# Attention: value products of a slot in one visit, and another order of the score products in a pair of units

**Trace summary.** How to read it: one execution, slowest core, us unless ns; L and a number is a source line. 1 busy time by engine, 2 the same in 40 slices (tenths; PEclk the granted TensorE clock), 3 DMA queues, 4 the chain that set the end, 5 groups by cost and what they waited for, 6 DMA issues and landing times. The chain is left out here.

```text
span 2400.6 us, 59846 instructions
## 1 busy us (share of the span) xinstructions
PE 2269.1 (95%) x23622; PEld 1649.9 (69%) x23622; DVE 1698.9 (71%) x4089; ACT 1633.7 (68%) x2958; POOL 863.7 (36%) x1013
## 2 busy tenths in 40 slices
PE   4999999999999999999999999994899999999997
PEld 2566666666666666666666666662699999999996
DVE  4777777777777777777777777763777777777764
ACT  3566676667666766667666766661788888888873
POOL 2222222223222322223222322222566666666643
PEclk8899999999999999999999999997899999999999
DMA  7223422332233322342233323213233333332221
GB/s 247 83 82 107 133 84 83 110 127 95 83 110 107 114 84 87 107 136 85 84 110 123 98 83 106 91 56 116 82 93 92 89 96 96 95 94 90 69 60 47
DMA packets 184394, 235.93 MB, mean 98 GB/s; under 512 B 19858, under 2 KB 127890, under 8 KB 183860
## 3 DMA queue, kind: packets, MB, share of 16 engines
q1 hardware_dynamic: 174916, 227.64, 29.1%
q0 software_dynamic: 9200, 4.47, 0.8%
HBM read 92.33 MB, written 35.85 MB: 53 GB/s over the span
## 5 line engine op out<-in xcount | busy, mean ns | idle before, releaser
L422 ACT ACTIVATE probs<-ex_bank 128x512 f32<-128x512 f32 x1280 | 700.9, 595 | 355.5 <-PE ex_bank L686 351.5
L658 PE MATMUL mx_bank<-k_st,q_st 63*128 63x256 f32 (+2 forms) x2048 | 586.5, 374 | 16.8 <-DVE row_max L551 11.6
L673 PE MATMUL ex_bank<-q_st,k_st 64*128 64x256 f32 (+2 forms) x2048 | 576.3, 370 | 16.4 <-ACT probs L422 15.6
L658 PEld LDWEIGHTS mx_bank<-k_st,q_st 63*128 63x128 f32 x2048 | 307.8, 187 | 181.2 <-issue 59.4
L319 POOL DMA_DIRECT2D q_st<-neg_max x256 | 141.4, 555 | 747.1 <-PE ex_bank L686 632.3
L551 DVE TENSOR_REDUCE row_max<-mx_bank 128x1 f32<-128x512 f32 x512 | 331.1, 684 | 83.8 <-PE mx_bank L686 82.4
L1176 DVE SCALAR_TENSOR_TENSOR f_ulo<-ut_ps,gain,f_uhi 128x512 fp32r<-128x512 f32 x256 | 192.3, 751 | 193.7 <-ACT f_uhi L1045 193.6
L779 PE MATMUL pv_bank<-probs,v_ones 128*32 128x512 f32 (+3 forms) x4096 | 328.5, 439 | 0.3 <-ACT probs L422 0.3
L673 PEld LDWEIGHTS ex_bank<-q_st,k_st 64*128 64x128 f32 x2048 | 298.9, 185 | 42.1 <-ACT probs L422 35.7
L554 DVE TENSOR_REDUCE row_max<-mx_bank 128x1 f32<-128x384 f32 x512 | 280.7, 548 | 0.0
L686 PE MATMUL mx_bank<-masks 64*128 64x64 bf16 (+1 forms) x3584 | 278.3, 197 | 0.0
(11 more groups left out here) (158 smaller groups left out, 4942.9 us busy)
## 6 DMA issues: line engine op xcount, KB each, us to landing
q_st<-dense_q_hi SPq DMA_DIRECT2D x128, 256.0 KB, 2.5
k_st<-dense_k_hi SPq DMA_DIRECT2D x128, 256.0 KB, 3.2
x<-in_x SPq DMA_DIRECT2D x32, 512.0 KB, 5.6
q_st<-dense_q_lo SPq DMA_DIRECT2D x64, 256.0 KB, 2.5
k_st<-dense_k_lo SPq DMA_DIRECT2D x64, 256.0 KB, 3.4
res<-in_x SPq DMA_DIRECT2D x32, 512.0 KB, 4.1
x_rows<-res SPq DMA_DIRECT2D x32, 512.0 KB, 4.5
f_x<-x_rows SPq DMA_DIRECT2D x32, 512.0 KB, 3.8
```

Of the source, the lines that this page charges most:

```text
L422: act.activation(probs[g % 2][:, u, :], ex_bank[u % 2][:, :], ACT.Exp).then_inc(exp_ok, 1)
L658: pe.matmul(bank[:, at:at + keys], q_st[q][rows, pair, P * block_:P * block_ + P], k_st[q][rows, pair, 0:keys], start=(half == 0), stop=False)
L673: pe.matmul(bank[:, at:at + T - first], k_st[q][rows, pair, P * keys:P * keys + P], q_st[q][rows, pair, first:T], start=(half == 0), stop= ...
```

**Starting point.**

| what | before |
|---|---|
| time, median of 3 runs | 2401.68 us (2401.6 to 2403.91) |
| profiled execution: its own time / span | 2402.36 us / 2400.6 us |
| busy share of the span: PE, DVE, ACT, POOL | 95%, 71%, 68%, 36% |
| 800 to 1200 us (attention), busy of 400 us: PE, DVE, ACT | 392.01, 296.70, 273.04 us |
| granted TensorE clock from 800 to 1200 us | 1.00 |

**Reference program.**

```
h = layernorm(x) * (1 + ca) + sa
q, k, v = split(h @ Wqkv)                        # 16 heads of 16
logits = q k^T / 4 + slope * (j - i), -inf where j > i
attn = softmax(logits)
x = x + ga * ((attn @ v) @ Wout)
x = x + gb * ffn(layernorm(x) * (1 + cb) + sb)   # ternary weights, 256 -> 1024 -> 256
```

**Patch.** The four value products of a head (one for each block of keys) are all issued after pair 1, where two were issued after pair 1 and two after pair 3. The copy of `pv_bank` moves from behind the exp of unit 7 to behind that of unit 5. In a pair, TensorE issues both units' maximum scores, then both units' exact scores, where it issued maximum, exact, exact, maximum; the masks are also issued for the maximum pass first, and then for the exact pass.

```diff
@@ -430,7 +430,7 @@
                             round_attn(b - 1, 0 if u == 5 else 1)
                         if s == 3 and u in (5, 9) and prep:
                             copy_values(b + 1, 0 if u == 5 else 1)
-                        if u == 7 and there(b + v):
+                        if u == 5 and there(b + v):
                             n_pv = GROUPS * (b + v) + vg
                             act.wait_ge(pv_ps, n_pv + 1)
 
@@ -690,19 +690,21 @@
                 max_here, exact_here = there(n), there(m)
                 steps = 2 if v in (1, 3) else 1
                 for step in range(steps):
-                    for u in (2 * v, 2 * v + 1):
-                        if u % 2 == 0 and max_here:
+                    units = (2 * v, 2 * v + 1)
+                    for u in units:
+                        if max_here:
                             max_scores(n, g, u, q, step)
+                    for u in units:
                         if exact_here:
                             exact_scores(m, mg, u, mq, step)
-                        if u % 2 and max_here:
-                            max_scores(n, g, u, q, step)
-                    for u in (2 * v, 2 * v + 1):
-                        for half in range(2):
+                    for half in range(2):
+                        for u in units:
                             if max_here:
                                 ins = mask(mx_of(n, g, u), 0, u % 2, v, step, half)
                                 if half == 1 and step == steps - 1:
                                     ins.then_inc(mx_ps, 1)
+                    for half in range(2):
+                        for u in units:
                             if exact_here:
                                 ins = mask(ex_bank[u % 2], 1, (u + 1) % 2, v, step, half)
                                 if half == 1 and step == steps - 1:
@@ -801,8 +803,8 @@
                         pe.wait_ge(sum_read, 1)
                     for pair in range(UNITS // 2):
                         unit_pair(b, s, par, b + e, eg, (par + e) % 2, pair)
-                        if pair in (1, 3) and there(b + v):
-                            for keys in VALUE_KEYS[pair - 1:pair + 1]:
+                        if pair == 1 and there(b + v):
+                            for keys in VALUE_KEYS:
                                 values(b + v, vg, (par + v) % 2, keys)
                         if pair == 0:
                             if there(b + m):
```

**Forecast.** TensorE was taken to bound attention, so its own order decides: about 0.75 us lost a slot over 128 slots is 96 us, and 2402 + 96 gives about 2498 us, between 2445 and 2535, with chance 0.90 of slower.

**After the run.** The edit cost 5.3% of the run time.

The changed kernel takes 2527.6 us (median of 4 runs, 2525.03 to 2533.76) against 2402.8 us: ratio 1.0531, 95% interval 1.0518 to 1.0545, so about 125 us slower. The prediction was 2498 us, 2445 to 2535. The profiled execution took 2525.43 us with a span of 2523.6 us.

What follows compares the result with a forecast made beforehand.

Steps and rivals of the forecast that it cites:

- The prediction's mechanism: Behind pair 3, the removed value visit had covered ScalarE's exps of units 6 and 7, so TensorE now waits; +0.75 us a slot.
- pair 4's wait: Before pair 4's second exact score, TensorE waits from about 1013.65 until about 1014.85, for the exp of unit 7.
- Joining two value visits: Behind pair 1, one value visit instead of two saves about 0.1 us a slot for entering and leaving.
- the balance of a slot: Pair 2 starts 1.1 us later; the projection after pair 4 wins back only 0.35 us: about +0.75 us a slot.
- Letting slots 3 and 0 cancel: Slot 3's exps slip half a us behind the earlier copy; slot 0's longer visit removes some waits; taken as net zero.
- The new order within a pair gives nothing by itself: In each pair's scores and masks, the same row halves and banks alternate, so the reordering gains zero.
- every other junction of pairs has work in between: Only pairs 3 and 4 would run back to back after the change; no wait was counted at other junctions.

**Why the prediction was right in direction and short in size.**

**Main cause.** The prediction's mechanism held in the main: the second value visit was what TensorE did while ScalarE and VectorE emptied the banks of pair 3 (units 6 and 7). With all value products behind pair 1, pair 4 follows pair 3 at once and its last scores wait: 1.01 us in a slot with a query or key projection, 1.40 us in slot 3. Joining the visits (and moving the copy) with the old order inside a pair took 2524.8 us, and the full change 2527.6 us, against 2401.4 and 2402.8 us before. With one of four key blocks and the copy put back behind pair 3, the kernel took 2464.2 us: 0.57 us of value work there left the stretch from pair 3 to the next projection as long as it was (3.07 against 3.06 us). That shows a wait that had been covered. The earlier copy is not this cause in the slots with a projection: the exps of units 6 and 7 start there 1.26 us after pair 3 does, against 1.21 us before.

**Where the wait ends.** The prediction let pair 4's wait end with the exp of unit 7, 1.2 us after pair 3 (measured: about 1.3). It left out VectorE: the reduction of unit 6 ends only 0.26 us ahead of that exp, and more of TensorE's work follows it. In the changed kernel 0.91 us lie between the maximum score that waits for it and the projection, as also with the exps of units 6 and 7 cut short; with the reductions cut short, 0.72 us lie between the exp's end and the projection. So both ways lead to the same start of the projection (1021.05 + 0.91 and 1021.25 + 0.72, measured 1021.96), and neither engine alone sets it. Accordingly, cutting the second reductions of units 6 and 7 from 384 to 32 columns gave nothing (2535.5 us), cutting their exps from 512 to 64 columns gave 11.5 us (2516.1 us), and cutting both gave 59 us (2468.9 us). The profile put the wait down to the reduction with the new order inside a pair, and to the exp with the old one, at nearly the same total time. The page "TensorEngine Tiling (Array Packing)" of the Trainium skill, section "PSUM Bottleneck", says that tiling speeds up TensorE but not the emptying of PSUM; this trace agrees in so far as a pair's scores and masks take about 1.1 us and its two exps 1.09 us, beside the copies that stand before them, but no run here goes without the tiling.

**Joining two value visits** was predicted to save about 0.1 us; it saved 0.14 (2.43 to 2.29 us). The same page, section "Key Properties", says that a change of the tiling mode drains TensorE. A visit fewer with the same products being 0.14 us shorter fits that; no run here separates a drain from other costs of entering.

**The step that was mis-sized** is the balance of a slot, 1.1 us of value work moved from behind pair 3 less what pair 4 gains by starting earlier: "Only 0.35 of the 1.1 us comes back: about +0.75 us a slot". In the slots it was read from, 0.87 us was lost and only 0.21 us came back (3.27 to 3.06 us from pair 3 to the projection): the exact scores came 2.40 us after pair 3's start, not 2.33, and 0.66 us of scores and masks followed them, not 0.6. Over 128 slots that is 15 us of the 29 us missed (125 against 96).

**Letting slots 3 and 0 cancel** was roughly but not quite right: the prediction set the later exps of slot 3 against waits that the longer visit takes away in slot 0. In slot 3 the earlier copy of the value bank does push the exps of units 6 and 7 back (they now start 1.60 us after pair 3 does, against 1.21 before), and the slot loses 1.26 us; slot 0 loses 0.66 us, since 0.26 us of its old wait in pair 2 went away under the longer visit. The two together are 0.17 us a sequence, about 5 us, above two projection slots. The slots explain 117 of the 125 us in all; of the rest, some 5 us lie at the end of attention, where the granted clock fell (last section). Pair 3 of slot 3 before began here:

```profile
1024.66 0.38 PE L658 MATMUL mx_bank<-k_st,q_st 63*128 63x256 f32 x1
```

Its exps started at 1025.87. The slot 3 rows of the changed kernel, PE and then ACT:

```profile
1044.45 0.39 PE L658 MATMUL mx_bank<-k_st,q_st 63*128 63x256 f32 x2
...
1046.92 0.50 PE L658 MATMUL mx_bank<-k_st,q_st 63*128 63x256 f32 x2 [0.95 <-DVE row_max L554]
1047.22 0.50 PE L673 MATMUL ex_bank<-q_st,k_st 64*128 64x256 f32 x4
...
1047.90 0.66 PE L734 MATMUL misc<-ident,attn 128*128 128x128 f32 x4
```

```profile
1045.58 0.62 ACT L438 ACTIVATE o_sum<-pv_bank 128x512 f32<-128x512 f32 x1
1046.05 1.12 ACT L422 ACTIVATE probs<-ex_bank 128x512 f32<-128x512 f32 x2
```

**"The new order within a pair gives nothing by itself"** missed by a little: the order alone cost 5.7 us (2407.1 against 2401.4 us). On top of the joined visit its share, 2.8 us, is within the spread of the runs.

**The trace before held a direct measurement** that the prediction did not use. In the last sequence there is no projection between pairs 2 and 3, so that these two run back to back in the kernel before as well, where the prediction said that every other junction of pairs has work in between. In its PE timeline they take 3.02 us from the end of one value visit to the start of the next (1582.53 to 1585.55), where the same two pairs take 0.80 + 1.13 us with a projection in between: 1.09 us of waiting, close to the 1.01 us that the change made.

```profile
1582.53 0.49 PE L658 MATMUL mx_bank<-k_st,q_st 63*128 63x512 f32 x1
...
1584.04 0.87 PE L673 MATMUL ex_bank<-q_st,k_st 64*128 64x256 f32 x2 [0.46 <-ACT probs L422]
...
1585.55 1.28 PE L779 MATMUL pv_bank<-probs,v_ones 128*32 128x384 f32 x16
```

**What to carry to other kernels.**

An engine that is busy 95% of the time is not indifferent to the order of its work: work without a dependence on the pipeline (here 1.2 us of value products) belongs between two bursts that share double-buffered banks, and moving it away exposes the latency of whoever empties the banks. Before moving such a block, look for a place in the same trace where the two bursts already run back to back; it gives the cost directly. When two consumers release the banks at nearly the same time, shortening one of them shows little or nothing (here 0 and 11.5 us, against 59 us for both), so the name beside a wait is not yet the cause: test both together.

**What the runs showed of the hardware that was not expected.**

The granted clock of TensorE fell in the last slots of attention, where the filler work between pairs runs out. After the change it was 0.93 on average from 1700 to 1715 us, with TensorE busy for 13.14 of the 15 us, and 0.50, the lower of its two levels (1.2 GHz), from 1715 to 1720 us; from 1720 to 1725 us it was 0.68 on average, and the joined value visit that began at 1720.22 took 3.75 us in place of 2.29. Before, the clock was 1.00 from 1600 to 1630 us, where TensorE was busy for 27.53 of the 30 us. What brought it down after the change was not tested. Windows of the kernel after (window; us, busy us and instructions of PE, PEld, DVE, ACT and POOL; PEclk, DMA share, GB/s), then of the kernel before:

```profile
1700.00:1715.00 15.00, 13.14 (x160) 8.70 (x158) 9.53 (x23) 7.58 (x15) 1.07 (x2) 0.93 0.02 3
1715.00:1720.00 5.00, 4.96 (x40) 3.41 (x41) 2.82 (x7) 1.70 (x4) 1.26 (x3) 0.50 0.01 3
1720.00:1725.00 5.00, 5.00 (x56) 2.12 (x53) 1.59 (x5) 1.18 (x3) 4.11 (x6) 0.68 0.01 3
```

```profile
1600.00:1630.00 30.00, 27.53 (x328) 16.71 (x330) 12.24 (x28) 18.71 (x35) 10.79 (x16) 1.00 0.06 20
```

The last stretch of attention, from the first slot without projections (1693.03 to 1756.01 us after, 1579.07 to 1632.14 before), is 9.9 us longer. Five of its six value groups had their visits joined by the change (those of the last stood together before as well), which is 4.6 us at the usual 0.92 us. The other 5 us or so go with the lower clock: the same 126 matmuls, from the end of one joined visit to the end of the next, took 11.35 us from 1697.60 to 1708.95 and 15.02 us from 1708.95 to 1723.97, and the clock was down again, at 0.72, from 1750 to 1756 us. In the steady slots it stayed at 1.00 in spite of the waits (800 to 1200 us, TensorE busy for 372.9 of 400 us).
